# A four-layer graph network on one core: source one-hots compared on VectorE, bf16 one-hot compares, chunked loads, and a last layer that multiplies unscaled rows by a scaled pair of matrices

## The edit

- Source one-hots: `ST` is no longer turned by TensorE from `Sbf` and copied by ScalarE. The source ids are loaded again in two halves, copied to all partitions (`ids0`, `ids1`, 8 KB per partition each), and VectorE compares them with its partition number, 8 instructions of 512 elements, straight into `ST`.
- `Dbf` and `Sbf`: ids are cast to bf16, each written twice side by side, and compared with a bf16 row of numbers, so that all operands are bf16.
- Wq and Wk are loaded as four chunks of input rows each, and TensorE takes each chunk as it arrives. The scores start head by head, the edge count comes after the values in one piece, and the first copy of the scores is on ScalarE, the sum of x and bo on GpSimd.
- One group of `Dbf` is turned, and the first edge attributes are transposed, before the attention product. The edge steps take the place of the source turns between the parts of F1 and of F2. Some loads are in another order.
- Last layer: rows are only centred, not scaled. `turners` holds the identity beside `Cn` (256 columns); ScalarE scales it by the reciprocal deviation of each node, and one product per 128 columns of `xs` gives both the transpose and the neighbour product. VectorE copies out one half, ScalarE the other.

```diff
@@ -61,6 +61,9 @@
...
         scol = sb("scol", [P, ET], I32)
+        dcol_twice = sb("dcol_twice", [P, ET, 2], BF16)
+        scol_twice = sb("scol_twice", [P, ET, 2], BF16)
+        numbers = sb("numbers", [P, N], BF16)
         Ahat = sb("Ahat", [P, N])
...
@@ -95,11 +98,11 @@
...
         other = overlay(("Dbf", 28, 4, BF16), ("Sbf", 52, 4, BF16), ("W1hi", 56, 8, F32R), ("W1lo", 64, 8, F32R),
-                        ("Wclo", 77, 1, F32R), ("xhi", 78, 1, F32R), ("xlo", 79, 1, F32R))
+                        ("ids0", 48, 4, I32), ("ids1", 87, 4, I32), ("Wclo", 77, 1, F32R), ("xhi", 78, 1, F32R), ("xlo", 79, 1, F32R))
         low = overlay(("Clo", 0, 32, F32R), ("Mlo", 64, 4, F32R))
...
                        ("WsT", 32, 4, F32), ("WnT", 36, 4, F32), ("uT", 40, 1, F32), ("aggT", 41, 1, F32), ("agg_sb", 42, 1, F32),
-                       ("nmT", 43, 1, F32), ("xb_late", 44, 1, F32), ("r1g", 45, 1, F32), ("p1g", 46, 1, F32), ("r0", 47, 1, F32),
+                       ("xb_late", 44, 1, F32), ("r1g", 45, 1, F32), ("p1g", 46, 1, F32), ("r0", 47, 1, F32), ("xn", 48, 2, F32),
                        ("G1", 78, 1, F32), ("G2", 79, 1, F32))
...
@@ -119,15 +122,20 @@
...
         ST, DT = edge["ST"], edge["DT"]
+        ST_by_tile = ST.rearrange("p (q o i s e) -> p q s i o e", q=PAIRS, o=2, i=GT, s=2)
+        row_ids = [other[f"ids{h}"].rearrange("p (e q i o) -> p q i o e", q=PAIRS, o=2, i=GT) for h in range(2)]
         W2hi, W2lo = chunks(edge["W2hi"], KC), chunks(edge["W2lo"], KC)
...
         W3, W4, WsR, WnR = chunks(last["W3"], 2 * KC), chunks(last["W4"], KC), chunks(last["WsR"], KC), chunks(last["WnR"], KC)
-        WsT, WnT, uT, aggT, nmT = (chunks(last[n], KC) for n in ("WsT", "WnT", "uT", "aggT", "nmT"))
+        WsT, WnT, uT, aggT = (chunks(last[n], KC) for n in ("WsT", "WnT", "uT", "aggT"))
         G1, G2 = chunks(last["G1"], KC), last["G2"]
...
         r1g, p1g, r0, G1sum = last["r1g"][:, 0:HID2], last["p1g"][:, 0:N], last["r0"][:, 0:HID2], last["r0"][:, HID2:2 * HID2]
+        turners, scaled = last["p1g"][:, N:3 * N], last["r1g"][:, HID2:HID2 + 2 * N]
+        xn = chunks(last["xn"], KC)
         ones = last["r0"][:, 2 * HID2:2 * HID2 + P]
...
@@ -159,22 +167,22 @@
-        DT_UNIT, ST_UNIT, C_UNIT = 0, G, 2 * G
+        DT_UNIT, C_UNIT = 0, G
         RING_STEPS = KC * (PAIRS - 1)
...
@@ -204,26 +212,29 @@
...
             sp.dma_start(xs[:, :], a["x"]).then_inc(S["x_in"], 16)
-            for h in range(2):
-                sp.dma_start(Wq[:, :, D // 2 * h:D // 2 * (h + 1)], w_view(a["L0_gnn_Wq"])[:, :, D // 2 * h:D // 2 * (h + 1)]).then_inc(S[f"wq_in{h}"], 16)
-            for h in range(2):
-                sp.dma_start(Wk[:, :, D // 2 * h:D // 2 * (h + 1)], w_view(a["L0_gnn_Wk"])[:, :, D // 2 * h:D // 2 * (h + 1)]).then_inc(S[f"wk_in{h}"], 16)
-            load_row("L0_gnn_bo")
+            for c in range(KC):
+                sp.dma_start(Wq[:, c, :], a["L0_gnn_Wq"][P * c:P * (c + 1), :]).then_inc(S[f"wq_in{c}"], 16)
+            for c in range(KC):
+                sp.dma_start(Wk[:, c, :], a["L0_gnn_Wk"][P * c:P * (c + 1), :]).then_inc(S[f"wk_in{c}"], 16)
             sp.dma_start(Wv, w_view(a["L0_gnn_Wv"])).then_inc(S["wv_in"], 16)
             load_row("L0_gnn_bv")
+            load_row("L0_gnn_bo")
             sp.dma_start(ea, a["edge_attr_64"].rearrange("(p t) n -> p t n", p=P)).then_inc(S["ea_in"], 16)
...
             sp.dma_start(F1, w_view(a["L0_gnn_W1"])).then_inc(S["f1_in"], 16)
+            sp.dma_start(W1raw, w_view(a["L1_gnn_W1"][0:2 * D, :])).then_inc(S["w1_in"], 16)
+            sp.wait_ge(S["pre_done"], C_UNIT)
+            sp.wait_ge(S["ct_done"], 1)
+            sp.dma_start(F2, w_view(a["L0_gnn_W2"])).then_inc(S["f2_in"], 16)
+            sp.wait_ge(S["wo_done"], 2)
+            for h in range(2):
+                sp.dma_start(other[f"ids{h}"], by_partition(a["src"][E // 2 * h:E // 2 * (h + 1)], E // 2)).then_inc(S[f"row_ids_in{h}"], 16)
             for name in EARLY_ROWS[4:]:
                 load_row(name)
-            sp.dma_start(W1raw, w_view(a["L1_gnn_W1"][0:2 * D, :])).then_inc(S["w1_in"], 16)
-            sp.wait_ge(S["pre_done"], ST_UNIT)
-            sp.wait_ge(S["ct_done"], 1)
-            sp.dma_start(F2, w_view(a["L0_gnn_W2"])).then_inc(S["f2_in"], 16)
-            sp.wait_ge(S["pre_done"], C_UNIT)
             sp.dma_start(W2raw, w_view(a["L1_gnn_W2"])).then_inc(S["w2_in"], 16)
@@ -262,6 +273,9 @@
...
+            pool.wait_ge(S["x_in"], 16)
+            pool.wait_ge(row_in["L0_gnn_bo"], 16)
+            pool.tensor_tensor(xw[:, :], xs[:, :], row["L0_gnn_bo"], ALU.add).then_inc(S["xw_ready"], 1)
             inverse_root(1, small[:, 1:2], small[:, 2:3], S["deg_ready"], S["dinv_ready"])
...
@@ -321,6 +335,8 @@
...
+            act.wait_ge(S["scores_done"], 1)
+            act.activation(y[:, :], bank[1][:, :], ACT.Copy).then_inc(S["s_copied"], 1)
             for o in range(2):
...
@@ -343,11 +359,12 @@
...
                 relu_out(i)
-                onehot_out(ST, ST_UNIT, 2 * i)
-                onehot_out(ST, ST_UNIT, 2 * i + 1)
+                if i >= 1:
+                    edge_term_out(range(i - 1, i))
             features_high(3)
-            edge_term_out(range(RING_STEPS))
+            edge_term_out(range(3, RING_STEPS))
             act.wait_ge(S["w2_in"], 16)
+            act.wait_ge(S["st_ready"], 2 * PAIRS)
             act.activation(W2hi[:, :, :], W2raw, ACT.Copy).then_inc(S["w2_hi"], 1)
...
@@ -405,6 +422,12 @@
...
+            act.wait_ge(S["turners_ready"], 2)
+            act.wait_ge(S["rstd_ready"], 6)
+            act.activation(scaled, turners, ACT.Copy, scale=rstd[:, 0:1]).then_inc(S["scaled_ready"], 1)
+            act.wait_ge(S["xn_done"], 2)
+            act.activation(flat(xn[:, 2:4, :]), bank[3][:, :], ACT.Copy).then_inc(S["xn_ready"], 1)
...
@@ -512,31 +535,37 @@
...
             pe.wait_ge(S["xT_ready"], 1)
-            for h in range(2):
-                pe.wait_ge(S[f"wq_in{h}"], 16)
-                features_by(bank[2], 0, (2 * h, 2 * h + 1), Wq, xT, KC, S["q_done"] if h else None)
+            def features_as_loaded(banks, w, arrived, signal):
+                per = KC // len(banks)
+                for c in range(KC):
+                    pe.wait_ge(S[f"{arrived}{c}"], 16)
+                    for j in range(KC):
+                        done = mm(quarter(banks[j // per], j), w[:, c, P * j:P * (j + 1)], xT[:, c, :],
+                                  start=c == 0 and j % per == 0, stop=c == KC - 1 and j % per == per - 1)
+                        if c == KC - 1 and j % per == per - 1:
+                            done.then_inc(signal, 1)
+            features_as_loaded((bank[2],), Wq, "wq_in", S["q_done"])
             pe.wait_ge(S["vecs_in"], 16 * len(COLS))
             nc.tensor.transpose(bank[7][:, 0:24], rowvecs[:, :], ident[0:24, 0:24]).then_inc(S["cols_done"], 1)
-            for h in range(2):
-                pe.wait_ge(S[f"wk_in{h}"], 16)
-                features_by(bank[3 + h], 0, (2 * h, 2 * h + 1), Wk, xT, KC, S["k_done"])
+            features_as_loaded((bank[3], bank[4]), Wk, "wk_in", S["k_done"])
...
-            pe.wait_ge(S["onehot_bf"], 2)
-            count_edges(range(8))
-            pe.wait_ge(S["qk_ready"], 2 * KC)
-            for h in range(HEADS):
-                o, j = h % 2, h // 2
+            for o in range(2):
                 part = slice(HEAD * o, HEAD * (o + 1))
-                done = mm(quarter(bank[1 + o], j), kT[part, j, :], qT[part, j, :], start=True, stop=True)
-            done.then_inc(S["scores_done"], 1)
+                for j in range(KC):
+                    pe.wait_ge(S["qk_ready"], KC + j + 1)
+                    done = mm(quarter(bank[1 + o], j), kT[part, j, :], qT[part, j, :], start=True, stop=True)
+                done.then_inc(S["scores_done"], 1)
             pe.wait_ge(S["wv_in"], 16)
             nodes_by(bank[3], xT, Wv, S["v_done"])
-            count_edges(range(8, ET)).then_inc(S["ct_done"], 1)
+            pe.wait_ge(S["onehot_bf"], 2)
+            count_edges(range(ET)).then_inc(S["ct_done"], 1)
...
@@ -547,14 +576,16 @@
...
                 mm(quarter(bank[3], j), v_sb[:, P * j:P * (j + 1)], uniform[:, :], start=j == 0, stop=False)
+            pe.wait_ge(S["ea_in"], 16)
+            turn_features(0)
+            pe.wait_ge(S["ident_bf_ready"], 1)
+            turn_onehots(Dbf, DT_UNIT, range(1))
             for o, j in ((o, j) for o in range(2) for j in range(KC)):
...
             done.then_inc(S["ao_done"], 1)
-            pe.wait_ge(S["ea_in"], 16)
-            turn_features(0)
             pe.wait_ge(S["wo_in"], 16)
...
@@ -562,10 +593,9 @@
...
                         done.then_inc(S["wo_done"], 1)
-            pe.wait_ge(S["ident_bf_ready"], 1)
             pe.wait_ge(S["cols_ready"], 1)
             pe.wait_ge(S["ct_read"], 1)
-            turn_onehots(Dbf, DT_UNIT, range(G))
+            turn_onehots(Dbf, DT_UNIT, range(1, G))
```

(101 more changed lines are left out.)

## The computation

```python
# x [128, 512], E = 4096 edges src, dst (sorted by dst), edge_attr_64 [4096, 64]; all float32
deg = jnp.maximum(segment_sum(ones, dst, 128), 1.0)
x = layernorm(x + L0(x));  x = layernorm(x + L1(x));  x = layernorm(x + L2(x));  x = layernorm(x + L3(x))

# L0, graph attention, 8 heads of 64, then a feed-forward of width 1024
q, k, v = x @ Wq + bq, x @ Wk + bk, x @ Wv + bv           # each 512 x 512
adj = zeros((128, 128)).at[src, dst].set(1.0)
scores = where(adj[:, None, :] == 0, -1e9, einsum('nhd,mhd->nhm', q, k) / 8)
attn = softmax(scores, axis=1)                             # over the heads
h1 = layer_norm(x + einsum('nhm,mhd->nhd', attn, v) @ Wo + bo, g1, be1)
return layer_norm(h1 + relu(h1 @ W1 + b1) @ W2 + b2, g2, be2)

# L1, edge network
h = mish(concatenate([x[src], x[dst], edge_attr]) @ W1 + b1)       # 4096 x 1088 by 1088 x 512
agg = segment_sum(mish(h @ W2 + b2), dst)                           # 4096 x 512 by 512 x 512
out = mish(concatenate([x, agg]) @ W3 + b3) @ W4 + b4
return norm(x + out) * gamma + beta

# L2: two graph convolutions with symmetric degree scaling, widths 512 -> 128 -> 512

# L3
neigh_mean = segment_sum(x[src], dst) / deg[:, None]
h = x @ W_self.T + neigh_mean @ W_neigh.T + bias
return norm(h) * gamma + beta
```

## The kernel as it stood

| | before |
|---|---|
| median of 3 runs | 247.41 us (247.07 to 248.42) |
| the profiled execution, its own time | 247.02 us |
| its span in the profile | 245.2 us |
| mean granted clock of TensorE | 0.991 |
| TensorE (PE) busy | 230.8 us, 94% |
| VectorE (DVE) busy | 153.8 us, 63% |
| ScalarE (ACT) busy | 123.5 us, 50% |
| GpSimd (POOL) busy | 5.6 us, 2% |
| DMA, mean over the span | 95 GB/s, 23.39 MB |

### Its profile

How to read it: one execution, slowest core, us unless ns; L and a number is a source line. 1 busy time by engine, 2 the same in 40 slices (tenths; PEclk the granted TensorE clock), 3 DMA queues, 4 the chain that set the end, 5 groups by cost and what they waited for, 6 DMA issues and landing times.

```text
span 245.2 us, 3285 instructions
## 1 busy us (share of the span) xinstructions
PE 230.8 (94%) x1263; PEld 187.0 (76%) x1263; DVE 153.8 (63%) x268; ACT 123.5 (50%) x227; POOL 5.6 (2%) x17
## 2 busy tenths in 40 slices
PE   7998999988999999999999999999999999998980
PEld 4966879765676788888888888888888889996760
DVE  2979766337479656775855947758659454374625
ACT  0415289767929943755735546557355343244000
POOL 0000000000000000000000000000000000000001
PEclk9999999999999999999999999999999999999996
DMA  7999995500480000008022040040000000000001
GB/s 229 294 415 406 408 326 212 174 1 0 153 275 2 0 0 0 3 0 317 25 78 96 0 172 4 0 171 0 0 3 0 0 0 3 0 0 0 3 0 44
DMA packets 12991, 23.39 MB, mean 95 GB/s; under 512 B 920, under 2 KB 3888, under 8 KB 12848
## 3 DMA queue, kind: packets, MB, share of 16 engines
q1 hardware_dynamic: 12192, 22.68, 25.9%
q10 hardware_dynamic: 784, 0.50, 0.7%
HBM read 22.92 MB, written 0.26 MB: 95 GB/s over the span
## 4 chain that ended last, share of the span: by engine, by line
PE 84%; DVE 7%; ACT 4%; issue 2%; POOL 1%; POOLq 0%; DVEq 0%; ACTq 0%
PE bank L644 36%; PE bank L627 12%; PE bank L449 9%; PE bank L458 6%; PE bank L505 4%; PE bank L654 3%; PE bank L655 3%; ACT C L282 2%; DVE Sbf L854 2%; DVE Dbf L854 2%; PE bank L438 1%; PE bank L480 1%; PE bank L468 1%; PE bank L432 1%; ACT DT L296 1%
## 5 line engine op out<-in xcount | busy, mean ns | idle before, releaser
L644 PE MATMUL bank<-W2hi,Hhi 128*128 128x512 f32 x128 | 49.8, 389 | 0.0
L644 PE MATMUL bank<-W2hi,Clo 128*128 128x512 f32 x128 | 49.8, 389 | 0.0
L644 PE MATMUL bank<-W2lo,Hhi 128*128 128x512 f32 x128 | 49.8, 389 | 0.0
L366 ACT ACTIVATE Mhi<-M 128x512 fp32r<-128x512 f32 x32 | 20.2, 632 | 45.4 <-DVE M L961 45.4
L966 DVE TENSOR_TENSOR Mlo<-M,Mhi 128x512 fp32r<-128x512 f32 x32 | 22.1, 690 | 24.4 <-ACT M L367 24.4
L961 DVE TENSOR_TENSOR M<-bank,b2r 128x512 f32<-128x512 f32 x32 | 22.0, 687 | 12.6 <-PE bank L655 7.6
L644 PEld LDWEIGHTS bank<-W2hi,Hhi 128*128 128x128 f32 x128 | 24.0, 188 | 5.0
L644 PEld LDWEIGHTS bank<-W2hi,Clo 128*128 128x128 f32 x128 | 24.0, 188 | 5.0
L644 PEld LDWEIGHTS bank<-W2lo,Hhi 128*128 128x128 f32 x128 | 24.0, 188 | 5.0
L359 ACT ACTIVATE Hhi<-C 128x512 fp32r<-128x512 f32 x32 | 20.0, 624 | 12.4 <-DVE C L947 12.1
L947 DVE TENSOR_TENSOR C<-bank,C 128x512 f32<-128x512 f32 x32 | 21.4, 689 | 5.1 <-PE bank L627 4.1
(11 more groups left out here) (191 smaller groups left out, 316.6 us busy)
## 6 DMA issues: line engine op xcount, KB each, us to landing
F<-in_L_gnn_W SPq DMA_DIRECT2D x2, 2048.0 KB, 13.5
W1raw<-in_L_gnn_W SPq DMA_DIRECT2D x1, 2048.0 KB, 17.2
W<-in_L_gnn_W SPq DMA_DIRECT2D x1, 2048.0 KB, 9.0
Wq<-in_L_gnn_Wq SPq DMA_DIRECT2D x2, 512.0 KB, 4.4
Wk<-in_L_gnn_Wk SPq DMA_DIRECT2D x2, 512.0 KB, 7.8
Wv<-in_L_gnn_Wv SPq DMA_DIRECT2D x1, 1024.0 KB, 11.8
ea<-in_edge_attr SPq DMA_DIRECT2D x1, 1024.0 KB, 14.4
Wo<-in_L_gnn_Wo SPq DMA_DIRECT2D x1, 1024.0 KB, 16.1
```

What stands on the lines that cost most here:

```text
L366: act.activation(Mhi[:, t, :], M[:, t, :], ACT.Mish)
L644: done = mm(ST2[t][:, :], x[:, c, e], w[:, c, :], start=c == 0 and i == 0, stop=c == KC - 1 and i == 2)
```

## A guess before measuring

TensorE, busy for 94% of the span, was taken as the bound, with gains only in the first 65 us and the last layer: 247.4 - 3.4 (front) - 0.2 (last layer) = 243.8 us, range 242.0 to 246.0.

## Timing with the edit

About level: a run takes 0.45% less time than it did.

The changed kernel takes 246.54 us (median of 7 runs, 245.86 to 246.63) against 247.41 us for the kernel before (7 runs): ratio 0.9955, 95% interval 0.9936 to 0.9974, so about 1.1 us less. The profiled execution took a span of 244.0 us against 245.2 us. The forecast was 243.8 us.

What follows compares the result with a forecast made beforehand.

Steps and rivals of the forecast that it cites:

- Up to F1: Front before F1: scores stop waiting for the one-hots; 0.5 us survives at the Wo product, 1.2 us by F1's start.
- the wait on the destination copies: Behind the Wo product: one destination group already turned, so most of another 0.7 us of the 2.08 us wait goes.
- bf16 compares take half: VectorE's two one-hots at the start: bf16 on both sides takes about half of 4.35 us each, freeing the scores.
- F1 to the end of F2: F1 stage through F2: 1.8 us of turns plus 1.26 us of wait gained, less 0.9 us for one more edge step.
- The turns: F1 stage: four source turns of 0.45 us each leave TensorE, 1.8 us gained.
- The wait: F1 stage, at 53 us: eight copies leave ScalarE, so TensorE's 1.26 us wait should go too.
- The step: Ahead of the end of F2: one more edge step stands there and costs 0.9 us.
- The compares just fit: VectorE: eight compares at 688 ns, 5.5 us, against 5.2 us idle before the residual and 4.3 us before W1lo.
- The forecast's way to a slower kernel: Strided int32 compares take 1.2 us or more each and hold the residual as before: 247.5 us; slower 0.03.
- The norm chain behind F2 sets the next start: Behind F2: VectorE's norm chain takes about as long as the 3.65 us wait at 58 us, so nothing extra is gained.
- The last layer: Tail: centring beside GpSimd's 0.56 us power, ScalarE scaling in place of the 0.56 us normalisation; 0.2 us gained.
- the same in columns: Last layer: the products of the new form stay the same in columns as before, so they add no time.

## Review

### Why the gain was a third of the forecast

The forecast was 3.6 us less: 1.2 us up to the start of F1, 2.2 us between there and the end of F2, 0.2 us in the last layer. The measured time fell by about 1.1 us (ratio 0.9955, 0.9936 to 0.9974). The main cause is the new place of the edge steps: TensorE saves 1.8 us of source turns and then pays 0.35 to 0.4 us for each place at which it goes from full 128-row products to the 64-row edge products and back, of which there are seven instead of three. With the same products and the same seven steps in four places instead of seven, the kernel took 244.72 us instead of 246.54 (ratio to before 0.9900 instead of 0.9955), and the stretch from F1 to the residual 20.56 us instead of 21.77. Of the 2.4 us by which the trace falls short of the forecast, 1.4 us are missing in this stretch, 0.6 us in the last layer and 0.3 us up to F1.

**Up to F1: right in kind, a little high.** Forecast 1.2 us, in the trace 0.86 us (34.03 to 33.17 us). The forecast had 0.5 us at the product with Wo and 0.7 us behind it; the trace has 0.38 us and 0.48 us. The scores did leave the one-hots behind, and the chain did hit the values and the edge count; the wait on the destination copies shrank from 2.08 to 1.58 us. With these early edits alone, the source one-hots still turned by TensorE and F1, F2 and the last layer as before, the ratio was 0.9973 (0.9959 to 0.9987). How the 0.86 us divides among the chunked loads, the order and the copies moved to other engines was not measured.

**"bf16 compares take half": true, and no gain from it.** They took 2.28 us instead of 4.4. With the int32 compares back in the changed kernel the ratio to before was 0.9939 (0.9918 to 0.9960), against 0.9955. By the program and the trace it was the order that freed the scores: the edge count, the only user of both one-hots there, moved behind the values, and the old compares end at 14.1 us, 2.11 us ahead of VectorE's next work. The order alone was not run.

**F1 to the end of F2: the step that failed.** The forecast priced the one added edge step at 0.9 us and put the change of place of all the steps at nothing; it also took the wait at its length in the chain. The sum was 1.8 us (turns) + 1.26 us (wait on ScalarE) - 0.9 us (one more step) = 2.16 us; the trace shows 0.74 us (22.51 to 21.77 us).
- The turns: 1.8 us, as forecast.
- The wait: 0.75 us of idle time, not 1.26. A piece of the chain is the length of the instruction that released TensorE, and TensorE was still working during its first part; the idle time stands in the timeline. About 0.3 us more went with it: the three steps around the idle time took 2.56 us of work (52.06 to 55.37 us, less 0.75), and three in a row are 0.90 + 0.68 + 0.68 us.
- The step: another step in a place that is there already costs 0.7 us (1.58 us for two, 0.90 for one).
- The rest, 1.8 + 0.75 + 0.3 - 0.7 - 0.74 = 1.41 us, is left for the four more places, 0.35 us each: single steps of 0.90 us against 0.79 us in pairs, F1 parts of 1.98 us behind an edge step and 1.84 us behind a turn, F2 pieces of 1.49 us against 1.30 us. Taking three places away again gave 1.21 us, 0.4 us each. The edge products are 64 rows by 128 columns, two side by side; the Trainium skill, "TensorEngine Tiling (Array Packing)", Key Properties, says that changing the tiling mode drains TensorE. The traces agree in kind: a step costs the same 0.90 us between fp32r products of 128 rows and 512 columns, and four such products behind it take 1.13 us instead of 0.91 us, so it is not the number type or the output shape. The 0.35 to 0.4 us for a place are from the runs; whether the 64 rows or the two products side by side make it was not separated.

**"The compares just fit": right.** Eight strided int32 compares took 4.86 us (forecast 5.5) and VectorE still had 1.50 us of idle before the residual. The forecast's way to a slower kernel, compares of 1.2 us each, did not come: they took 0.61 us each.

**"The norm chain behind F2 sets the next start": right.** The 1.60 us gained at the residual arrives as 1.64 us at 225 us; ScalarE's old 3.65 us piece behind F2 hid nothing more.

**The last layer: wrong sign.** Forecast 0.2 us gained, measured 0.41 us lost in the trace (11.40 to 11.81 us); alone, it made the kernel before slower (ratio 1.0027, 1.0016 to 1.0038), and without it the new front reached 0.9925. The forecast had the products "the same in columns". Read by instructions they are not: the transposes were four instructions for four blocks, a full fp32 product is two for each, so the identity half now passes twice (2,048 columns instead of 1,536). The loss in the trace has three parts.
- The products over `xs`: 0.20 us (1.99 us against 1.79 us for transposes and neighbour products together). The 512 columns more are 0.43 us, but about 0.2 us of the old 1.79 us had been a wait for the second half of the rows.
- The copy behind them: 0.19 us. It is twice as wide, the weight load waits 0.32 us for it, the first product with the weights starts 0.09 us later still, and the first four of these products take 1.13 us instead of 1.03.
- The start: 0.03 us (1.25 to 1.28 us from VectorE's aggregate to the first product over `xs`). The forecast counted on a normalisation of which only the first half was waited for. That first half is the 0.56 us (both halves took 0.99 us), and the scaling in its place takes 0.52 us with 0.06 us more of hand-over in front of it, so nothing was gained.

### What to carry to other kernels

Filling gaps with products of another row count has a price for each visit: put small products one behind the other as far as the PSUM ring allows, and price a visit (here 0.35 to 0.4 us) apart from a step (0.7 us). Take the value of a wait from TensorE's idle time in the timeline, not from the length of the piece in the chain. Before folding a transpose into a product, count instructions and columns on both sides: an fp32 product passes twice where the transpose passes once.

### What the runs showed of the hardware beyond that

- TensorE's products at the start run at about half their later rate for a time that differs between executions, while the granted clock of the stretch reads 1.00 (the 2.4 GHz level) throughout. Five 128x512 bf16 products at 1.58 us took 2.32 us, and the same five ahead of the last layer 1.24 us. In the kernel before, the four such products behind the transposes of x took 1.34 us and the keys started at 9.55 us; with only the last layer changed, so the same code up to there, they took 1.91 us and the keys started at 10.66 us:

```profile
4.54 1.91 PE L476 MATMUL bank<-ident 128*128 128x512 bf16 x4
```

  F1 then starts 0.7 us later: with the old front at 34.69 us instead of 34.03, with the new one at 33.88 us instead of 33.17. The early edits gain 0.86 us up to F1 between two early starts (34.03 to 33.17 us) and 0.84 us between two late ones (34.69 to 33.85 us). Counted from the keys the old front takes 24.48 us after an early start and 24.03 us after a late one, so that count is not a fair measure. The cause of the two starts stays open.
- GpSimd's sum of x and the bias (15.92 to 17.18 us, both operands in SBUF) held up a VectorE operation with both operands in SBUF that otherwise takes 0.42 us (1.15 us here); the VectorE operation before it, which reads PSUM, kept its 0.69 us. The changed kernel's timeline:

```profile
15.92 1.26 POOL L278 TENSOR_TENSOR xw<-xs,rows 128x512 f32<-128x512 f32 x1 [14.69 <-DMA rows<-in_L_gnn_bo]
...
16.32 1.15 DVE L905 TENSOR_TENSOR y<-y 128x256 f32<-128x256 f32 x1
```

  It looks held, not slowed: in the five traces with the new front this operation started at 16.12 to 17.04 us and took 0.47 to 1.38 us, and in every one it ended 0.27 to 0.29 us after GpSimd's did. The Trainium skill, "GPSIMD Engine Reference", Key points, says that GpSimd shares its SBUF interfaces with VectorE and contends with instructions of two SBUF inputs; the traces agree. In the changed kernel's profiled execution this cost nothing, since TensorE was still at the values. With the old last layer put back, and the same front, the operation took 1.38 us and stood on the chain, and from the keys to F1 it was 23.66 us (9.55 to 33.21 us) instead of 23.43 us.
